# Two more banks alternated, four rests on GpSimd, and VectorE's rests one step sooner in the norm of the first block

### Which function is being tuned?

```python
def block0(x, c, ...):                      # 16 heads of 32, weights rounded to three levels
    xn = rmsnorm(x, g1) * (1 + scale) + shift
    q, k, v = split(bitlinear(xn, w_qkv, b_qkv))      # bitlinear rounds its input to 8 bits per row
    attn = softmax(q @ k.T * hd ** -0.5)
    x = x + bitlinear(attn @ v, w_proj, b_proj)
    xn = rmsnorm(x, g2) * (1 + scale2) + shift2
    return x + bitlinear(gelu(bitlinear(xn, w_fc1, b_fc1)), w_fc2, b_fc2)

def block1(x, cond, ...):                   # one head of 512
    h = film(rmsnorm(x, norm1_w), cond, film1_w, film1_b)
    Q, K, V = h @ q_w + q_b, h @ k_w + k_b, h @ v_w + v_b
    x = x + softmax(Q @ K.T * 512 ** -0.5) @ V @ proj_w + proj_b
    h = film(rmsnorm(x, norm2_w), cond, film2_w, film2_b)
    return x + gelu(h @ mlp_w1 + mlp_b1) @ mlp_w2 + mlp_b2
```

### What was edited?

Four things are edited. The heads 12 to 15 take banks 4 and 5 in turn. The jobs of the second block from `("fc1", 0, 0)` on change their parity, so that this tile has the same bank as the transpose before it, and the last tile of a sample no longer has the bank of the next sample's first. The rests 48, 52, 56 and 60 of the probabilities pass from VectorE to GpSimd in the seven passes of the loop. In VectorE's order each rest of a query stands one step sooner, and the first rest of a value stands ahead of `whole0` by itself.

```diff
 EXTRA_DVE = (17, 22, 25, 30, 34, 38)
-LOW_DVE = [e for e in range(KC * HEADS) if e >= FIRST_DVE or e in EXTRA_DVE]
+EXTRA_POOL = (48, 52, 56, 60)
+LOW_DVE = [e for e in range(KC * HEADS) if (e >= FIRST_DVE or e in EXTRA_DVE) and e not in EXTRA_POOL]
...
-    jobs.extend((("o", h), 4) for h in range(H))
+    jobs.extend((("o", h), 4 if h < H - G else 4 + h % 2) for h in range(H))
...
-    return [(name, 6 + n % 2) for n, name in enumerate(names)]
+
+    twice = names.index(("fc1", 0, 0))
+    return [(name, 6 + (n - (n >= twice)) % 2) for n, name in enumerate(names)]
...
-            o = banks[:, 4, 0:TT * 2 * LOW].rearrange("p (t s n) -> p t s n", t=TT, s=2)
+            o = banks[:, plan0["o", h][0], 0:TT * 2 * LOW].rearrange("p (t s n) -> p t s n", t=TT, s=2)
...
             def both(i, j):
+                lows1(j, Q[0:1])
                 if i is not None:
                     gain0(dve, i, 0)
-                lows1(j, Q[0:1])
+                lows1(j, Q[1:2])
                 if i is not None:
                     shift0(dve, i, 0, (0, 1))
                     amax0(dve, i, 0, (0,))
-                lows1(j, Q[1:2])
+                lows1(j, Q[2:3])
                 if i is not None:
                     shift0(dve, i, 0, (2, 3))
                     amax0(dve, i, 0, (1,))
-                lows1(j, Q[2:3])
+                lows1(j, Q[3:4])
                 if i is not None:
                     amax0(dve, i, 0, (2, 3))
                     scales0(dve, i, 0, 0)
-                lows1(j, Q[3:4] + V[0:1])
+                lows1(j, V[0:1])
                 if i is not None:
                     whole0(dve, i, 0)
                     diagonals(dve, i)
```

### Where does the old version spend its time?

One profiled execution on the slowest core, in us unless ns is written; L12 is line 12 of the kernel. 1 busy time (PEld: TensorE's weight loads), 2 busy tenths in 40 slices (PEclk: granted clock), 3 DMA queues, 4 the chain that ended last, 5 costly groups with the idle time before them and its releaser, 6 DMA issues.

```text
span 2249.5 us, 40536 instructions
## 1 busy us (share of the span) xinstructions
PE 1994.8 (89%) x13314; PEld 1008.6 (45%) x13491; DVE 1531.0 (68%) x2693; ACT 1146.7 (51%) x2082; POOL 736.8 (33%) x677
## 2 busy tenths in 40 slices
PE   5778868899988998899989998899988998899889
PEld 3245334544444444544444444444444444544434
DVE  4666667875788757875688767875788757875422
ACT  5376653744456443744456443844456443854230
POOL 2164432631245103631244112631244212631021
PEclk8889989999999999999999999999999999999989
DMA  7533633021321223031421223021321223011212
GB/s 268 177 116 143 215 131 99 26 101 41 129 71 46 78 95 99 26 104 39 131 67 45 79 95 99 26 104 39 130 69 40 85 92 102 26 64 50 94 38 94
DMA packets 85529, 200.87 MB, mean 89 GB/s; under 512 B 7612, under 2 KB 48864, under 8 KB 73144
## 3 DMA queue, kind: packets, MB, share of 16 engines
q1 hardware_dynamic: 80296, 183.27, 24.2%
q10 hardware_dynamic: 5008, 14.71, 1.8%
HBM read 161.97 MB, written 35.72 MB: 88 GB/s over the span
## 4 chain that ended last, share of the span: by engine, by line
PE 40%; issue 30%; POOL 16%; DVE 7%; ACT 5%; DMA 1%; POOLq 0%; ACTq 0%; DVEq 0%; SPq 0%
POOL memory L1239 11%; PE banks L1416 8%; PE banks L1417 8%; PE banks L1418 8%; PE banks L1309 5%; PE banks L1374 5%; DVE memory L994 2%; POOL memory L986 1%; PE banks L1291 1%; PE banks L1360 1%; POOL memory L1162 1%; ACT memory L1027 1%; POOL memory L1456 1%; DVE memory L1001 1%; DVE memory L1009 1%
## 5 line engine op out<-in xcount | busy, mean ns | idle before, releaser
L1417 PE MATMUL banks<-memory 128*128 128x512 bf16 x1512 | 574.8, 380 | 22.2 <-DVE memory L1488 6.6
L1416 PE MATMUL banks<-memory 128*128 128x512 bf16 x1438 | 550.9, 383 | 21.8 <-DVE memory L1664 7.1
L1418 PE MATMUL banks<-memory 128*128 128x512 bf16 x1491 | 566.8, 380 | 1.3
L1239 POOL TENSOR_TENSOR memory<-memory 128x512 bf16<-128x512 f32 x304 | 340.4, 1141 | 313.2 <-ACT memory L1228 311.3
L1228 ACT ACTIVATE memory<-banks 128x512 f32<-128x512 f32 x512 | 290.7, 598 | 136.8 <-PE banks L1221 133.9
L1642 POOL TENSOR_TENSOR memory<-memory 128x512 bf16<-128x512 f32 x128 | 144.6, 1132 | 583.6 <-DVE memory L1637 583.6
L1171 PE MATMUL banks<-memory 96*128 96x512 bf16 x512 | 191.4, 401 | 74.1 <-DVE memory L1183 38.9
L1416 PEld LDWEIGHTS banks<-memory 128*128 128x128 bf16 x1536 | 149.3, 97 | 218.4 <-DVE memory L1664 19.3
L1183 DVE TENSOR_REDUCE memory<-banks 128x1 f32<-128x512 f32 x320 | 207.9, 680 | 43.7 <-PE banks L1171 43.3
L1418 PEld LDWEIGHTS banks<-memory 128*128 128x128 bf16 x1536 | 148.9, 97 | 187.4 <-issue 5.4
L1417 PEld LDWEIGHTS banks<-memory 128*128 128x128 bf16 x1536 | 152.3, 99 | 166.1 <-issue 4.9
(11 more groups left out here) (175 smaller groups left out, 2948.4 us busy)
## 6 DMA issues: line engine op xcount, KB each, us to landing
memory<-weight_parts SPq DMA_DIRECT2D x80, 1024.0 KB, 4.8
memory<-head_parts SPq DMA_DIRECT2D x192, 128.0 KB, 2.8
head_parts<-memory SPq DMA_DIRECT2D x64, 256.0 KB, 2.8
memory<-in_x SPq DMA_DIRECT2D x32, 256.0 KB, 3.5
memory<-ada_rows SPq DMA_DIRECT2D x16, 512.0 KB, 4.5
memory<-in_L_cond_w_fc ACTq DMA_DIRECT2D x2, 4096.0 KB, 14.4
memory<-in_L_cond_mlp_w SPq DMA_DIRECT2D x8, 1024.0 KB, 7.5
weight_parts<-memory SPq DMA_DIRECT2D x8, 1024.0 KB, 4.9
```

What stands on the lines that cost most here:

```text
L1239: eng.tensor_tensor(prob_lo[:, e % RING], expo[:, e % RING], prob_hi[:, e % RING], ALU.subtract).then_inc(ok.sem, 1)
L1416: pe.matmul(bank, lh, rh, start=(k == 0), stop=False)
L1417: pe.matmul(bank, lh, rl, start=False, stop=False)
L1418: mm = pe.matmul(bank, ll, rh, start=False, stop=(k == KC - 1))
```

### What were the times without the change?

| what | value |
|---|---|
| time, median of 3 runs | 2246.85 us (2246.66 to 2249.62) |
| profiled execution, its own time | 2251.33 us |
| its span in the trace | 2249.5 us |
| mean granted TensorE clock | 0.971 of full speed |
| TensorE matmul busy | 1994.8 us (89%) |
| VectorE busy | 1531.0 us (68%) |
| ScalarE busy | 1146.7 us (51%) |
| GpSimd busy | 736.8 us (33%) |

### Did it help?

The edit hardly moved the run time (-0.22%).

| what | before | after |
|---|---|---|
| median of 20 runs | 2248.82 us (2246.33 to 2253.12) | 2243.91 us (2238.66 to 2246.36) |
| ratio of the runs, 95% interval | | 0.9978 (0.9973 to 0.9984) |
| profiled execution, its own time and its span | 2251.33 and 2249.5 us | 2242.70 and 2240.9 us |
| mean granted TensorE clock | 0.971 | 0.971 |

The change makes the kernel 4.9 us faster, 0.22%. The forecast was 2230 us, 17 us under the median that stood ahead of it, and the range of 2222 to 2239 us misses the time.

What follows compares the result with a forecast made beforehand. TensorE was taken to bound the loop pass, with VectorE deciding at the two stalls the change touches. Seam 7 us, last sample 1 us and end of attention 9 us sum to 17 us, giving 2230 us, range 2222 to 2239 us.

Steps and rivals of the forecast that it cites:

- At the seam two stops of TensorE go, 1.8 us a pass, the norm takes some of it back, 1.0 us a pass is kept, 7 us: Seam between samples: waits for a bank and the first query's rest vanish, 1.8 us a pass; later scales leave 7 us.
- 1 us for the last sample, which has no norm beside it: Seam of the last sample: 1 us gained, since no norm runs beside it.
- At the end of the attention a second bank and one rest in four on GpSimd let the last head start about 1.5 us sooner; of 10.5 us in seven passes I keep 9: End of attention: ScalarE's exponentials become the limit, the last head starts about 1.5 us sooner; 9 of 10.5 us kept.
- The new repeat of a bank, between the last transpose and the first product of the MLP, costs nothing: Start of the MLP: reusing the bank costs nothing, since the product comes many slots later in a loop pass.
- GpSimd's rests slow VectorE's and make the last head late: End of attention, part of the strongest counter-case: with later norm transposes, about 2255 us; chance of slower by over 0.2%: 0.02.
- the norm's transposes 1 us later: Norm at the seam, part of the same counter-case: later scales delay its transposes by 1 us a pass.
- the last term: End of attention: the 9 us kept of 10.5 us in seven passes, from the last head starting sooner.

### Why was the prediction wrong?

**Main cause of the measured gain.** The seam carries it: from the transposes of the second block's input to the end of the first norm's transposes a pass takes 25.95 us instead of 26.71 us, 0.76 us a pass in the mean of seven, 5.3 us in all, with a total gain of 4.9 us. Here TensorE no longer stops for a bank between two samples, VectorE makes the second block's query rests one step sooner, and ScalarE then rounds as soon as the norm's scales are ready. In this stretch either half alone does less: VectorE's new order alone kept 0.33 us a pass, the new parity of the banks alone 0.06 us. The times of whole kernels don't show this as clearly: the parity alone ran at 0.9992 of the time before, within its uncertainty, but the order alone at 0.9979, as far below as the whole change, since some 2 us of its gain are not from the seam; in the middle of the attention TensorE's granted clock fell less often in it.

**"At the seam two stops of TensorE go, 1.8 us a pass, the norm takes some of it back, 1.0 us a pass is kept, 7 us": right in kind, a quarter too large.** The 1.8 us rested in part on a wrong row. Of the 7.1 us in eight waits that were put down to the bank at the seam, seven waits are another one in the middle of a pass, which is still there after the change (6.3 us). The stops at the seam stood in a row of their own, 6.1 us in six times. By luck the sums agree, but there were six such seams and not seven. These six gained 0.9 us each (26.90 to 25.98 us), and the first pass, which has no such stop, lost 0.2 us because the gain of its norm now waits for the query's rest. Before the change the scales of the norm were ready 1.8 us before ScalarE began to round, since on ScalarE the first value's bf16 part stands ahead, and that product came late behind two stops of TensorE. These are rows of the kernel before:

```profile
839.44 0.17 DVE L1020 TENSOR_SCALAR memory<-memory 128x4 f32<-128x4 f32 x1
840.95 0.60 ACT L1535 ACTIVATE memory<-banks 128x512 bf16<-128x512 f32 x1 [1.91 <-PE banks L1418]
841.44 2.55 ACT L1027 ACTIVATE memory<-memory 128x512 f32<-128x512 f32 x4
```

Afterwards the rounding starts right behind the scales, and the way from the start of the gain to the end of the transposes is 13.70 us instead of 15.49 us. But the gain itself starts about 1.0 us later, behind one query rest. The difference is what stayed: the later start takes back 1.0 us of the 1.8 us, where the forecast let it take 0.8 us. The stop at the seam didn't go whole either: of its 1.01 us TensorE kept 0.46 us of idle time before the next product after the wait for the bank had gone (the row says "issue"). What this idle time is stays open.

**"1 us for the last sample, which has no norm beside it": held.** From the last sample's transposes to the next stop that both kernels have, TensorE took 30.28 us instead of 31.32 us, and it was the same 30.28 us with the parity alone.

**"At the end of the attention a second bank and one rest in four on GpSimd let the last head start about 1.5 us sooner; of 10.5 us in seven passes I keep 9": wrong, and nearly all of the miss.** The stretch from the last transposed maxima to the division didn't get shorter; it went from 19.34 to 19.44 us. The step fails in three places, all of which the runs showed.

1. The 1.52 us that TensorE stood before the last head was charged to the bank because the bank came last. The row of the rests of that head ended only 0.3 us before it (955.91 plus 2.49 us is 958.40; the head started at 958.73). A wait covers all that ends inside it, and taking one cause away pays only down to the next. With a second bank alone this stretch was 0.18 us a pass shorter, the kernel took 2245.79 us against 2247.39 us before, and the same product then waited 1.4 us for the rest.
2. Most of the relief of VectorE didn't come about. A GpSimd rest lengthens VectorE's rest beside it: three took 2.28 us in the last head, and 1.90 us where GpSimd's were cut to 8 columns. Over the whole kernel each moved rest spared VectorE 0.60 us and cost it 0.36 us again (130.3 us busy with the narrow rests, 140.5 us with the whole ones, 28 of them). With the other edits kept and the four rests returned to VectorE the kernel took 2239.84 us, 0.9965 of the kernel before, against 0.9978 for the whole change, and this stretch 19.15 us against 19.44 us. The price can be higher: with all VectorE work kept and the four GpSimd rests added, the kernel took 2262.32 us, 22.5 us more than with none of these four, and each of them cost VectorE 0.70 us, as much as one rest of its own takes (0.68 us).
3. Even a free relief was worth little. With GpSimd's rests cut to 8 columns, VectorE idled 0.70 us for exponentials, and the stretch was 0.12 us shorter than with all rests on VectorE. The row for it stood in the trace of before:

```profile
955.76 1.58 ACT L1228 ACTIVATE memory<-banks 128x512 f32<-128x512 f32 x3 [0.27 <-PE banks L1221]
```

The last three exponentials ended at 957.34 us, and a rest takes 0.68 us, so the last rest could not end much before 958.0 us, and of the 1.5 us at most half was ever there.

The Trainium skill, "SBUF — State Buffer", section "Who interferes with whom", states that an instruction of VectorE with two SBUF inputs contends with a GpSimd instruction that reads SBUF. The rests are such a pair, and the traces agree: 0.36 us for each GpSimd rest in the changed kernel, 0.70 us where VectorE had no gaps. The same page calls the shared pair an exclusive lock; by that, as an estimate, a GpSimd rest, most of which take 1.04 us, would block VectorE for up to 1.04 us if it came first, and both means here are below that.

**"The new repeat of a bank, between the last transpose and the first product of the MLP, costs nothing": held.** The part of a pass that holds both was equal before and after (130.7 us), and the parity alone cost no time.

**"GpSimd's rests slow VectorE's and make the last head late", named as the strongest way to the other side: half of this was real.** GpSimd's rests did make the last head late, by 0.29 us a pass (19.15 to 19.44 us), but against the kernel before that is 0.10 us a pass, and the other half, the norm's transposes 1 us later, didn't come: they came 0.76 us sooner.

**In sum:** 7 times 0.76 us at the seam and 1.0 us at the last sample, less 7 times 0.10 us at the end of the attention, is 5.6 us, and the medians say 4.9 us. The forecast was 7 + 1 + 9 = 17 us: the last term is nearly all of the miss. The 0.7 us between 5.6 and 4.9 us is less than falls of the granted clock move (last section), and no run here separates them.

### What carries over to other kernels?

Before a wait is counted as won, look up what else ends inside it: the gain of removing the last releaser reaches only to the next one, here 0.2 us of 1.5 us. Before elementwise work with two SBUF inputs is moved from VectorE to GpSimd, while VectorE runs the same kind of work, its price on VectorE belongs in the sum: here 0.36 us of the 0.60 us that each moved instruction spared, and what was left only uncovered a wait for the next engine. Cutting the moved instruction to a few columns, or running it on both engines, measures that price directly. A row of waits with a count has to be matched with places in the timeline before it is charged to one of them: here seven of eight stood elsewhere. Where two engines alternate in a fixed order, an earlier job on one and an earlier product on the other can pay more together than alone: here 0.76 us a pass against 0.33 and 0.06 us.

### What did the runs show of the hardware?

The price of a GpSimd rest on VectorE was not the same in two runs. Where VectorE made all its own rests without a gap it was 0.70 us each (146.7 us busy to 166.2 us, 28 rests), and the stretch from the last transposed maxima to the division paid 0.75 us each (19.15 to 22.17 us, four of them). Where VectorE made one rest in four less and idled for exponentials it was 0.36 us each (130.3 to 140.5 us, 28 rests).

TensorE's granted clock falls in some passes and not in others, and this moves the time as much as the change does. In the third pass of the changed kernel, in the first part of the middle of the attention, the windows read (busy us of TensorE, its weight loads, VectorE, ScalarE and GpSimd, then the granted clock, DMA share and GB/s):

```profile
874.00:876.00 2.00, 0.60 (x2) 0.11 (x2) 2.00 (x3) 1.05 (x3) 0.00 (x0) 1.00 0.00 0
...
878.00:879.00 1.00, 1.00 (x4) 0.29 (x2) 1.00 (x2) 0.00 (x0) 0.00 (x0) 0.50 0.41 153
879.00:880.00 1.00, 1.00 (x4) 0.33 (x3) 1.00 (x2) 0.00 (x0) 0.00 (x0) 0.50 0.31 110
```

and at the same place of the kernel before:

```profile
878.00:880.00 2.00, 0.67 (x3) 0.11 (x2) 2.00 (x3) 1.05 (x3) 0.00 (x0) 1.00 0.00 0
880.00:882.00 2.00, 1.40 (x8) 0.94 (x10) 1.86 (x4) 1.18 (x3) 0.00 (x0) 1.00 0.36 131
```

In both, TensorE was busy for about a third of two microseconds while it waited for VectorE's maxima; in one the clock then fell to half (1.2 GHz) for some 3 us, in the other it stayed at 2.4 GHz. A pass with the fall takes 21.2 us instead of 20.05 us there and wins 0.3 us back in the next part, so it costs about 0.85 us. Three of seven passes had it in the profiled execution before, six after, and none to six in those of the experiments. It is not the only fall. In the same six passes the changed kernel has another of some 3 us near the end of the middle, at 925 us in the third pass, which costs 0.3 us or so, and the kernel before has others there that cost up to 1.2 us. The whole middle, from the first scores to the last transposed maxima, takes 75.2 us in a pass without such a loss, in every kernel, and up to 77.6 us with them. Why one pass has them and the next not is open, and so is whether an edit far away moves them. By this, one execution can differ from another of the same kernel by several microseconds, and the span of a single profile (8.6 us less after) is no measure of a change of 5 us.
